# Input blocks laid out anew and the last head's tail reordered, in an attention and FFN layer on eight cores

### What does this kernel compute?

```python
def layer(x):                        # x: 2 x 1024 x 512, float32
    h = layernorm(x)                 # over 512, eps 1e-5
    q = (h @ Wq.T) -> 32 heads of 16     # Wq 512 x 512
    k = (h @ Wk.T) -> 8 heads of 16      # Wk 128 x 512
    v = (h @ Wv.T) -> 8 heads of 16
    q, k = rope(q), rope(k)
    a = softmax(causal(q @ k.T / 4)) @ v     # four q heads share a k/v head
    x = x + a @ Wo.T
    h = layernorm(x)
    return x + (silu(h @ Wg.T) * (h @ Wu.T)) @ Wd.T   # 1376 wide
```

### What does the change do?

x lies in DRAM as four blocks of two tiles, each contiguous, and is loaded by four transfers of 512 KB instead of two of 256 KB and three of 512 KB. The weights of keys and first queries and the other weights become two arrays. VectorE makes the shift (minus mean times inverse deviation) only for the tiles that ScalarE scales. On ScalarE the first split of the keys stands ahead of the copy of the last transposed tile. TensorE begins with 13 instead of 9 dummy products. In the last head the residual products stand at the head's start, the products with the values and the projections come in another order, and the moments of the first half of the second layer norm are made on ScalarE (a sum, then a sum of squares) instead of VectorE. The two halves are transposed with dummy products between them. `ALONE` is 0, so the branches with `t < ALONE` are empty.

```diff
-X_LOADS = [slice(0, 1), slice(1, 2), slice(2, 4), slice(4, 6), slice(6, 8)]
+X_LOADS = ST // 2
+NORM_BY_ACT = [t for t in range(ST) if t not in NORM_BY_DVE]
+ALONE = 0
 VALUES_AFTER = {3: [(1, 2)], 6: [(0, 0)], 10: [(0, 1)]}
+LAST_VALUES_AFTER = {3: [(1, 2)], 5: [(0, 0)], 8: [(0, 1)]}
+RESIDUAL_AFTER = {1: 0, 2: 1}
+PROJECT_AFTER = {4: 0, 6: 1, 10: 2}
...
             def load_x(i):
-                cols = slice(X_LOADS[i].start * HID, X_LOADS[i].stop * HID)
-                sp.dma_start(early[:, cols], x_keys[:, cols]).then_inc(x_loaded[i], 16)
+                sp.dma_start(early[:, 2 * i * HID:2 * (i + 1) * HID], x_keys[i * P:(i + 1) * P, :]).then_inc(x_loaded[i], 16)
...
-            for i in range(3):
-                load_x(i)
+            load_x(0)
+            load_x(1)
             load_w(0)
-            for i in range(3, len(X_LOADS)):
-                load_x(i)
+            load_x(2)
+            load_x(3)
...
+            part(0, 0)
             copy_xn_t(ST - 1)
-            part(0, 0)
             part(0, 1)
...
             act.activation(scratch[:, :], eps[:, :], ACT.Sqrt)
-            for a in range(OT):
-                std_of(ST + a, ST + a + 1)
-            act.wait_ge(shift_done, ST + 1)
+            act.wait_ge(y_done, 1)
+            act.activation(xn2[:, 0, :], y_ps[0], ACT.Copy, scale=-1.0 / HID, accum_out=neg_mean[:, :]).then_inc(neg_mean_done, 1)
+            act.wait_ge(neg_mean_done, 1)
+            act.activation(xn2[:, 0, :], y_ps[0], ACT.Square, bias=neg_mean[:, :], accum_out=squares[:, :]).then_inc(squares_done, 1)
+            act.wait_ge(squares_done, 1)
+            act.activation(std[:, ST:ST + 1], squares[:, :], ACT.Sqrt, bias=eps[:, :], scale=1.0 / HID).then_inc(std_done, 1)
+            act.wait_ge(shift_done, len(NORM_BY_ACT) + 1)
             act.activation(xn2[:, 0, :], y_ps[0], ACT.Identity, bias=shift[:, ST:ST + 1], scale=rstd[:, ST:ST + 1]
                            ).then_inc(xn2_done[0], 1)
+            act.wait_ge(var_done, ST + 1)
+            act.activation(std[:, ST + 1:ST + 2], mean_var[:, ST + 1:ST + 2, 1], ACT.Sqrt, bias=eps[:, :]).then_inc(std_done, 1)
...
-                inverse(t, t + 1, t)
+                inverse(t, t + 1, t, t in NORM_BY_ACT)
...
-            keep_warm(9)
+            keep_warm(13)
...
-                    if n == NKV - 1 and e in (3, 5, 7):
+                    if n == NKV - 1 and e in RESIDUAL_AFTER:
+                        residual(RESIDUAL_AFTER[e])
+                    if n == NKV - 1 and e in PROJECT_AFTER:
                         for a in range(OT):
-                            project((e - 3) // 2, a)
+                            project(PROJECT_AFTER[e], a)
             times_values(NKV - 1, 2)
-            residual(1)
-            project(LAST_PAIR, 0)
-            residual(0).then_inc(y_done, 1)
+            project(LAST_PAIR, 0).then_inc(y_done, 1)
             stay_warm(3)
             project(LAST_PAIR, 1).then_inc(y_done, 1)
-            for a in range(OT):
-                turn_x2(a)
-            stay_warm(6)
+            turn_x2(0)
+            stay_warm(3)
+            turn_x2(1)
+            stay_warm(5)
...
-        arrays = {"x_keys": x[b][order].reshape(ST, P, HID).transpose(1, 0, 2).reshape(P, ST * HID), ...
+        arrays = {"x_keys": x[b][order].reshape(X_LOADS, 2, P, HID).transpose(0, 2, 1, 3).reshape(X_LOADS * P, 2 * HID), ...
```

More of the change, by code:

```diff
@@ L53 @@
 LAST_TILE = {cut.stop // P - 1: c for c, cut in enumerate(K_CUTS)}
-X_LOADS = [slice(0, 1), slice(1, 2), slice(2, 4), slice(4, 6), slice(6, 8)]
-LOAD_OF = {t: i for i, tiles in enumerate(X_LOADS) for t in range(tiles.start, tiles.stop)}
+X_LOADS = ST // 2
 NORM_BY_DVE = (1, 3, 5)
+NORM_BY_ACT = [t for t in range(ST) if t not in NORM_BY_DVE]
+ALONE = 0
 XT = 4
@@ L132, in max_room, with build @@
     return 0
-def build(nc, x_keys, x_own, wqkv_t, wo_t, wgu_t, wd_t, cos_t, sin_t, masks, v_rows, ones, out):
+def build(nc, x_keys, x_own, wkq_t, wvq_t, wo_t, wgu_t, wd_t, cos_t, sin_t, masks, v_rows, ones, out):
     with ExitStack() as ctx:
@@ L188, in build @@
         scratch = sb("scratch", [P, 1])
+        neg_mean = sb("neg_mean", [P, 1])
+        squares = sb("squares", [P, 1])
         own = sb("own", [P, OT, HID])
@@ L223, in build @@
         by_sin = [x_in[:, RRING + s, :] for s in range(RRING)]
-        x_loaded = [sem(f"x_loaded{i}") for i in range(len(X_LOADS))]
+        x_loaded = [sem(f"x_loaded{i}") for i in range(X_LOADS)]
         w_loaded = [sem(f"w_loaded{p}") for p in range(2)]
@@ L238, in build @@
         shift_done = sem("shift_done")
+        neg_mean_done = sem("neg_mean_done")
+        squares_done = sem("squares_done")
         xn_done = [sem(f"xn_done{by_dve}") for by_dve in range(2)]
@@ L388, in load_x @@
             def load_x(i):
-                cols = slice(X_LOADS[i].start * HID, X_LOADS[i].stop * HID)
-                sp.dma_start(early[:, cols], x_keys[:, cols]).then_inc(x_loaded[i], 16)
+                sp.dma_start(early[:, 2 * i * HID:2 * (i + 1) * HID], x_keys[i * P:(i + 1) * P, :]).then_inc(x_loaded[i], 16)
             def load_w(p):
-                blocks, size = W_PIECES[p], KT * P
-                sp.dma_start(w_qkv[:, blocks, :, :].rearrange("p b k c -> p (b k c)"),
-                             wqkv_t[:, blocks.start * size:blocks.stop * size]).then_inc(w_loaded[p], 16)
+                sp.dma_start(w_qkv[:, W_PIECES[p], :, :].rearrange("p b k c -> p (b k c)"), (wkq_t, wvq_t)[p]).then_inc(w_loaded[p], 16)
             def store_k(c):
@@ L586, in normalise @@
             def normalise(t):
-                act.wait_ge(shift_done, t + 1)
+                act.wait_ge(shift_done, NORM_BY_ACT.index(t) + 1)
                 if t >= XN:
@@ L665, in _ @@
             for t in range(ST):
-                if t + 1 < ST:
+                if ALONE <= t < ST - 1:
                     std_of(t + 1, t + 2)
@@ L671, in _ @@
                     copy_xn_t(t - 1)
+                if t < ALONE:
+                    std_of(t + 1, t + 2)
+            part(0, 0)
             copy_xn_t(ST - 1)
-            part(0, 0)
             part(0, 1)
@@ L753, in key_moments @@
             def key_moments(t):
-                dve.wait_ge(x_loaded[LOAD_OF[t]], 16)
+                dve.wait_ge(x_loaded[t // 2], 16)
                 moments(t, x_in[:, t, :])
@@ L812, in _ @@
             for t in range(ST):
-                if t + 1 < ST:
+                if ALONE <= t < ST - 1:
                     key_moments(t + 1)
-                inverse(t, t + 1, t)
+                inverse(t, t + 1, t, t in NORM_BY_ACT)
                 if t in NORM_BY_DVE:
                     normalise(t)
+                if t < ALONE:
+                    key_moments(t + 1)
             cos_part(0)
@@ L912, in _ @@
             last_values(1)
-            for a in range(OT):
[L915 to L921, removed]
+            dve.wait_ge(std_done, ST + 1)
+            dve.reciprocal(rstd[:, ST:ST + 1], std[:, ST:ST + 1]).then_inc(rstd_done, 1)
+            dve.wait_ge(rstd_done, ST + 1)
+            dve.tensor_tensor(shift[:, ST:ST + 1], neg_mean[:, :], rstd[:, ST:ST + 1], ALU.mult).then_inc(shift_done, 1)
+            dve.wait_ge(y_done, 2)
+            dve.bn_stats(stats[:, ST, :], y_ps[1]).then_inc(stats_done, 1)
+            dve.wait_ge(stats_done, ST + 1)
+            dve.bn_aggr(mean_var[:, ST + 1, :], stats[:, ST, :]).then_inc(var_done, 1)
+            inverse(ST + 1, ST + 2, ST + 1, False)
+            dve.tensor_scalar(xn2[:, 1, :], y_ps[1], mean_var[:, ST + 1, 0:1], rstd[:, ST + 1:ST + 2],
+                              ALU.subtract, ALU.mult).then_inc(xn2_done[1], 1)
             for a in range(OT):
@@ L1098, in project @@
                     pe.wait_ge(wo_loaded, 16)
-                    pe.wait_ge(max_read, ST * NKV)
                 pe.wait_ge(attn_done, pair + 1 + (a if pair == LAST_PAIR else 0))
-                return pe.matmul(y_ps[a], attn[:, pair, a * P:(a + 1) * P], wo[:, pair, :], start=(pair == 0), stop=False,
+                return pe.matmul(y_ps[a], attn[:, pair, a * P:(a + 1) * P], wo[:, pair, :], start=False, stop=False,
                                  skip_group_check=True)
             def residual(a):
-                pe.wait_ge(own_in, 16)
-                return pe.matmul(y_ps[a], ident[:, :], own[:, a, :], start=False, stop=False, skip_group_check=True)
+                if a == 0:
+                    pe.wait_ge(own_in, 16)
+                    pe.wait_ge(max_read, ST * NKV)
+                pe.matmul(y_ps[a], ident[:, :], own[:, a, :], start=True, stop=False, skip_group_check=True)
             def stay_warm(n):
@@ L1161, in _ @@
                         issued += 1
-                    for back, b in VALUES_AFTER.get(e, []):
+                    for back, b in (VALUES_AFTER if n < NKV - 1 else LAST_VALUES_AFTER).get(e, []):
                         if n >= back:
                             times_values(n - back, b)
```

(22 more changed lines are left out.)

### What did one profiled run look like?

How to read it: one execution, slowest core, us unless ns; L and a number is a source line. 1 busy time by engine, 2 the same in 40 slices (tenths; PEclk the granted TensorE clock), 3 DMA queues, 4 the chain that set the end, 5 groups by cost and what they waited for, 6 DMA issues and landing times.

```text
span 181.1 us, 3915 instructions; the slowest of 8 cores (177.6 to 181.1 us)
## 1 busy us (share of the span) xinstructions
PE 162.4 (90%) x1459; PEld 124.1 (69%) x1459; DVE 114.7 (63%) x282; ACT 92.7 (51%) x197; POOL 55.7 (31%) x102
## 2 busy tenths in 40 slices
PE   6349997899888999998999899986999999999992
PEld 6249996687644656554566545552999999999991
DVE  1279888297789787984998587067427555554221
ACT  3246846712273787675777886462643333442211
POOL 7910100000335313132321553500004666654400
PEclk9957999999999999999999999999699999999999
DMA  6899312562597314487381248070003320000003
GB/s 135 178 328 347 98 43 66 159 141 61 119 218 245 104 34 106 105 257 173 111 303 40 85 117 290 5 237 0 0 0 116 112 80 0 4 0 0 0 0 116
DMA packets 13928, 20.52 MB, mean 113 GB/s; under 512 B 5283, under 2 KB 7843, under 8 KB 13779
## 3 DMA queue, kind: packets, MB, share of 16 engines
q1 hardware_dynamic: 13910, 20.28, 39.8%
HBM read 18.14 MB, written 2.10 MB: 112 GB/s over the span
## 4 chain that ended last, share of the span: by engine, by line
PE 69%; DVE 7%; DMA 7%; issue 6%; ACT 5%; POOL 2%; SPq 1%; POOLq 0%; ACTq 0%; DVEq 0%
PE banks L1184 18%; PE banks L1196 8%; PE banks L1066 8%; PE banks L1085 7%; PE banks L1045 7%; DMA early<-in_x_keys 4%; PE banks L1101 4%; PE banks L968 4%; PE banks L980 3%; PE banks L1068 3%; DMA q_stack<-neg_max 2%; PE banks L958 2%; ACT probs L634 2%; PE banks L1110 2%; PE banks L1092 1%
## 5 line engine op out<-in xcount | busy, mean ns | idle before, releaser
L795 DVE CUSTOM_DVE_ANT_0 masked<-banks,mask 128x1024 bf16<-128x1024 f32 (+3 forms) x64 | 45.8, 750 | 12.4 <-PE banks L1045 11.5
L634 ACT ACTIVATE probs<-banks 128x384 f32<-128x384 f32 (+3 forms) x88 | 41.0, 522 | 21.4 <-PE banks L1068 21.4
L1066 PE MATMUL banks<-q_stack,k_stack 115*128 115x512 bf16 (+4 forms) x96 | 31.9, 377 | 1.8 <-DMA q_stack<-neg_max 0.7
L1045 PE MATMUL banks<-k_stack,q_stack 112*128 112x512 bf16 (+1 forms) x96 | 27.0, 344 | 2.4 <-DVE maxima L795 1.6
L1184 PE MATMUL banks<-xn_hi,up_hi 128*128 128x256 f32 (+1 forms) x88 | 25.2, 287 | 0.0
L1184 PE MATMUL banks<-xn_lo,up_hi 128*128 128x256 f32 (+1 forms) x88 | 25.1, 285 | 0.0
L1184 PE MATMUL banks<-xn_hi,up_lo 128*128 128x256 f32 (+1 forms) x88 | 25.0, 284 | 0.0
L1068 PE MATMUL banks<-hidden,ident 128*128 128x64 bf16 (+1 forms) x96 | 22.7, 236 | 0.0
L1066 PEld LDWEIGHTS banks<-q_stack,k_stack 115*128 115x128 bf16 x96 | 10.0, 104 | 14.1 <-ACT probs L634 6.7
L526 POOL CAST wd_hi<-wd_raw 128x512 fp32r<-128x512 f32 (+1 forms) x8 | 9.7, 1208 | 31.4 <-PE banks L1196 31.4
L1085 PE MATMUL banks<-probs,v_all 128*32 128x256 f32 (+7 forms) x448 | 18.1, 291 | 0.3 <-ACT o_vals L648 0.3
(11 more groups left out here) (120 smaller groups left out, 278.5 us busy)
## 6 DMA issues: line engine op xcount, KB each, us to landing
up_raw<-in_wgu_t SPq DMA_DIRECT2D x10, 512.0 KB, 5.1
wd_raw<-in_wd_t SPq DMA_DIRECT2D x10, 256.0 KB, 3.5
early<-in_x_keys SPq DMA_DIRECT2D x3, 512.0 KB, 10.1
k_stack<-k_rows_dram SPq DMA_DIRECT2D x6, 192.0 KB, 4.4
q_stack<-q_rows_dram SPq DMA_DIRECT2D x6, 192.0 KB, 3.7
w_qkv<-in_wqkv_t SPq DMA_DIRECT2D x1, 1024.0 KB, 14.2
wo<-in_wo_t SPq DMA_DIRECT2D x1, 1024.0 KB, 8.0
k_rows_dram<-k_parts SPq DMA_DIRECT2D x2, 384.0 KB, 2.9
```

Source lines behind the costliest of these rows:

```text
L634: act.activation(probs[:, step % PRING, at:at + cols], ring_ps[i % ERING][:, 0:cols], ACT.Exp, scale=SCALE).then_inc(ring_read, 1)
L795: dve.tensor_tensor_reduce(masked[:, i % MRING, 0:w], max_ps[:, b0:b0 + w], mask[:, SEQ - w:], 1.0, NEG, ALU.add, ALU.max, maxima[:, n % 2 ...
L1045: mm = pe.matmul(max_ps[:, b0 + k0:b0 + k1], stack_of(n)[0:STACK, :, g], k_stack[0:STACK, n, k0:k1], start=True, stop=True)
L1066: pe.matmul(to, k_stack[0:STACKM, n, t * P:(t + 1) * P], stack_of(n)[0:STACKM, h0 * GR:(h0 + hc) * GR, t:], start=True, stop=False)
```

### What were the times without the change?

| what | value |
|---|---|
| median time | 183.02 us |
| time of the profiled execution | 182.84 us |
| its span, slowest core (core 2) | 181.1 us |
| spans of all cores | 177.6 to 181.1 us |
| mean granted TensorE clock, core 2 / core 1 | 0.972 / 1.000 |
| TensorE busy | 162.4 us (90%) |
| VectorE / ScalarE / GpSimd busy | 114.7 / 92.7 / 55.7 us |
| share of the chain of waits that is TensorE | 69% |
| moments of tile 0 start, core 2 / core 1 | 3.73 / 3.85 us |
| moments of tile 2 start (it comes with the third transfer), core 2 / core 1 | 9.76 / 7.43 us |
| tile 1 transposed from, core 2 / core 1 | 11.42 / 10.31 us |
| first key product issued, core 2 / core 1 | 12.32 / 11.21 us |
| first FFN product, core 2 / core 0 | 130.26 / 128.16 us |

### Did it help?

Run time went down by 1.2%.

| what | before | after |
|---|---|---|
| median time | 183.0 us (12 runs) | 180.34 us (12 runs, 179.5 to 182.53) |
| ratio | | 0.9879, 95% interval 0.9851 to 0.9907 |
| profiled execution, its slowest core | 182.84 us, 181.1 us | 179.74 us, 178.0 us |
| spans of all cores in it | 177.6 to 181.1 us | 176.5 to 178.0 us |
| all cores of all runs: median span | 178.9 us | 177.2 us |

The change made the kernel 1.2% faster, 2.2 us by the ratio. The ratios and the medians over cores leave out the few runs in which a die ran at a lower clock and the kernel took over 1.5% longer than its fastest run. (The last two rows for before are from 22 runs of the kernel before beside the first experiments, those for after from 11 runs.) A typical core gained 1.7 us, the slowest of a run 2.4 us.

A forecast was written before the change was run, and what follows sets the result against it. TensorE was taken to bound the kernel nearly everywhere, so only its gaps could be won: 0.3 + 0.5 + 1.2 = 2.0 us, plus 0.4 us for a chance at the start, 183.0 - 2.4 = 180.6 us, range 178.5 to 182.6 us.

The forecast's parts named there:

- nothing for the warm-up: Start: the longer warm-up of TensorE, like the dropped shifts, was counted as nothing.
- 0.3 us for the transfers: Start: second block of x still sets the path, same bytes ahead, one transfer less; 0.3 us expected.
- the 1.1 us named for such a core: Start: upper gain expected on a core like core 2, where x's third transfer held things up until 9.73 us.
- 0.5 us for the first split: Rotary stage: split ahead of the last tile's copy starts VectorE 0.5 us sooner; last key product's 0.6 us delay harmless.
- The last head: 1.2 us on every core: Last head to FFN: the FFN starts 1.0 to 1.6 us sooner, taken as 1.2 us.
- the 1.8 us by which the early residuals delay the last values: Last head: residuals, about 0.9 us each, move ahead, so the last values end about 1.8 us later, at 121.4 us.
- ScalarE's route for the first half: Second layer norm: the first half's route on ScalarE costs 3.4 us, to 125.7 us.
- the scaling of the second half as the last step: Second layer norm: second half scaled by 127.0 us instead of 127.3 us, only four transpositions following.
- The first half was projected: Last head: first half projected by 122.3 us instead of 123.47 us, its inverse sums made underneath the last values.
- the second half's projection: Last head: after 2.15 us on VectorE and 0.9 us on TensorE, done at 124.5 us instead of 125.0 us.

The follow-up runs named there:

- The new tail alone: Kernel before plus the last head's order, early residuals, new second norm and staggered transpositions, nothing of the start: 181.27 us beside 182.48 us, ratio 0.9936.
- The new start alone: Changed kernel with its tail as before, keeping blocks of x, two weight arrays, 13 dummy products, fewer shifts, first split ahead of last copy: ratio 0.9952.

### Why was the prediction right, and where its steps were not?

**The main cause.** The kernel became 1.2% faster (ratio 0.9879, 2.2 us), from two nearly equal parts. The new tail alone gave 1.2 us (ratio 0.9936), chiefly because TensorE no longer waits 2.06 us in one piece at the second layer norm: before, that wait was followed on some cores by the lower clock, 1.2 GHz, through the transpositions or the dummy products behind them and into the FFN, and the slowest core sets the time. With the old norm put back into the changed kernel the ratio rose to 1.000, all of the gain. The new start alone gave 0.9 us (ratio 0.9952), mainly by its longer warm-up: with 9 dummy products instead of 13 the last tile of the start came 0.64 us later.

**Time and direction.** The forecast of 180.6 us, faster but within 2%, against 180.34 us measured, was right. That it came so close is in part luck: it counted 0.5 us for a reordered split that gained nothing, and nothing for the warm-up, which gained about as much.

**The start: 0.3 us for the transfers, nothing for the warm-up.** The term for the warm-up was mis-sized. With 9 dummy products instead of 13 in the changed kernel the last tile was transposed from 20.59 us instead of 19.95 us: 0.64 us for four small products (0.5 to 0.7 us against each of the seven profiles with 13). They keep TensorE at work until 6.1 to 7.5 us instead of 5.2 to 5.8 us, and tile 1's transposition then ran at 2.4 GHz from its start or its middle on five of eight cores (three of eight in a second profile) instead of at 1.2 GHz on all. Part of it is given back: in the eight profiles with 13 products, 10 of 64 cores had the low clock for a stretch at the first exponential and needed about 1.0 us more from there to the last values; in the three with 9 products none of 24 did. The transfers did less than their landing times promise: the second block was read at 6.6 to 8.6 us instead of 6.7 to 9.8 us, but VectorE's scaling of tile 1 ended at 10.2 us on all of those cores, because GpSimd was filling two arrays until 9.9 us. So a core that got its block early won nothing, and only late ones like core 2 (11.42 us before) came down to 10.28 us, which was the 1.1 us named for such a core. The median core had tile 1 transposed 0.2 us sooner. With the fills moved away the median core gained a further 0.95 us.

**The rotary stage: 0.5 us for the first split.** This step failed. The first subtraction does start 0.5 us sooner behind the last tile. But the copy that was moved back is what TensorE waits for, and ScalarE's next work waits for TensorE: the first keys' product runs behind the last key product, the queries' and a values' product. With the old order back in the changed kernel the stage took 10.17 us from the last tile's transposition instead of 10.43 us, and the time was the same (0.9881 and 0.9879). The step looked only at which reader of the key product VectorE was, and not at the queue on TensorE behind it.

**The last head: 1.2 us on every core.** The sum came out as measured, 1.2 us with the tail alone, but by another way. Right were the 1.8 us by which the early residuals delay the last values (1.9 us), ScalarE's route for the first half (3.03 us, forecast 3.4 us) and the scaling of the second half as the last step. The first half was projected 0.8 us sooner, forecast 1.2 us. Wrong was the second half's projection, forecast 0.5 us sooner: counted from the first exponential it ended as late as before (73.43 us and 73.37 us on core 0). The times it was compared with were those of core 2, which had already lost 0.8 us in its heads (68.9 us from the first exponential to the last values, 68.1 us on core 0). Only the shorter way from the second half's scaling to the FFN, 1.58 us instead of 1.92 us, as only four transpositions and five dummy products follow there, gained time on an undisturbed core, one whose clock does not fall there: 0.3 us, not 1.2 us. The rest of the tail's gain was the clock, which the forecast quoted without naming it: six dummy products took 2.46 us on core 2, where a core at 2.4 GHz took 1.34 us.

**Why the metric moves more than an undisturbed core.** The slowest core sets the time. In 22 runs the kernel before had a typical core of 178.9 us and a slowest of 180.7 us; cores whose mean granted clock was 0.972, the lowest that was common, had a median of 181.1 us, those at 0.981 one of 178.7 us. Of those 22 runs 12 had a core at 0.972 or less. With the new tail alone, behind the same start, none of ten runs had one, and the slowest core took 179.4 us in the median; with the whole change it took 178.3 us. (The mean clock tells of the norm only between kernels with the same start, as 13 dummy products raise it too: with the new start and the old tail none of seven runs had such a core either.) In the profiles with the old norm, before and with the norm put back, 6 of 16 cores had the low clock behind the 2.06 us wait; in the eight with the new norm, 1 of 64, and that one had the last head's old order and a wait of 1.6 us. The Trainium skill, "TensorE: Matmul & The Clock Gate", section "What's actually happening", says that the throttled state is the default and activity releases it; the granted clock in these rows agrees.

**Order and norm need each other.** In the tail the first half comes off TensorE 0.8 us sooner by the new order, which ScalarE's longer route needs. With the old order and the new norm the way from the first exponential to the FFN was 77.9 us, longer than the 77.6 us of before; with the new order and the old norm it was 77.7 us on an undisturbed core (core 3); with both it is 77.3 us.

**What stays open.** The parts do not add up exactly: with the old norm put back the kernel still has the new start, worth 0.9 us alone, yet its ratio was 1.000 (0.9959 to 1.0041). It ran in a session in which every profiled core had a granted clock of 0.81 for 8 to 15 us in the FFN, and neither the changed kernel nor the start alone was measured in that session. Whether the contiguous blocks help the slowest core is open too: with the old layout one core of eight got its first block at 7.35 us (first key product at 12.03 us), and the ratios, 0.9912 and 0.9879, have overlapping intervals. The effect of the dropped shifts was not isolated. The low clock at the norm was made rare by shorter waits and by dummy products between the transpositions together; these were not taken apart.

### What carries over to other kernels?

Where eight cores are timed by the slowest, look for what strikes some cores only: here a wait of 2 us on TensorE, harmless in the chain of waits of most cores, cost a few of them over a microsecond, and more than half of the runs had such a core. Splitting the wait, with useful work first and dummy products between, was worth more here (1.2 us) than what it saved on a core whose clock had not fallen (0.3 us). Before a copy is moved back behind other work of its engine, follow the queue of the engine that waits for it to the end, not only to its next reader; and before a load is made earlier, check whether something of fixed time, here a fill on GpSimd, holds what comes behind it.

### What did the runs show of the hardware?

- VectorE's scaling of a 128x512 float32 tile with two scalars per partition took 0.55 us where GpSimd was not filling arrays in SBUF. Begun ahead of or beside the two fills (7.4 to 9.9 us), it ended at 10.2 us, 0.3 us behind the second, however early it began, and so took up to 2.98 us. The moments of a tile, 0.69 us, were not stretched where they ran beside a fill (from 7.43 us on core 1 of before). The Trainium skill, "GPSIMD Engine Reference", section "Specifications", says that GpSimd's way into SBUF is shared with VectorE and that instructions in a two-port mode or with two inputs there contend; "VectorE: DVE Perf Modes", section "Mode 2×_2P — use both read ports for one tensor", puts this kind of operation into such a mode. The trace agrees for the scaling.
- Eight transpositions of 128x128 took 1.09 us at 2.4 GHz and 1.97 us where the clock had fallen ahead of them, after a wait of 2.06 us; at the norm, after waits of at most 0.8 us, it did not fall on any core of seven profiled executions.
- The granted clock had a third level between the two: in the profiles of three kernels, all run in one session, it was 0.81 for 8 to 15 us of the FFN on all eight cores, with TensorE busy all the time, and the FFN took 0.9 to 1.7 us longer on cores without a low clock at the norm.
- A ScalarE pass over a 128x512 PSUM bank that also sums took 0.60 us as a copy and 0.69 us as a square, and 0.19 us more for reading the sum.
